# A decoder layer on eight cores: float32 mixer projections, a convolution as taps off TensorE, one tile of routing weights, and another call order

## The edit

The seven projections of the mixer in each block (k, v, q, input gate, decay, output gate, output) are single float32 products of the weights as they were loaded, so the splitting of these weights and of x, the silu output and the gated output is gone. The convolution runs as one scaled copy on ACT (with the bias) and three multiply-adds on DVE for each of two chunks of 128 channels. The three layer norms go through their statistics tile by tile, and x is loaded tile by tile. Hidden rows of the routed experts are reordered so that every tile of 128 holds 16 rows of each expert; one tile of routing weights, made by a transpose, then serves all 11. The constants come as float16 and are widened by ACT. The last four routed tiles of block 1 are weighed and rounded on DVE and not on GpSimd. The idle matmuls at the start are two, and others stand between steps of block 1. The order of calls is new on every engine: block 0 runs further ahead of block 1.

```diff
+            def first_tap(i, c):
+
                 act.wait_ge(*xt_ps.at(i, 1))
-                act.activation(both(xt_h[i]), bank_a[i][:, :], ACT.Copy).then_inc(xt_high.sem, 1)
...
+                act.wait_ge(conv_bias_scaled, 1)
+                n = CONV * c + CONV - 1
+                act.activation(conv[i][:, c, :], bank_a[i][:, c * TOK:(c + 1) * TOK], ACT.Identity, scale=convw[:, n:n + 1],
+                               bias=conv_bias_x[:, c:c + 1]).then_inc(conv_first.sem, 1)
+
+            def keep_x(i, c):
+                act.wait_ge(*xt_ps.at(i, 1))
+                act.activation(x_kept[i][:, c, :], bank_a[i][:, c * TOK:(c + 1) * TOK], ACT.Copy).then_inc(xt_kept.sem, 1)
...
+            def across(out, w, x, i, ready):
+
+                for k in range(KC):
+                    pe.wait_ge(*ready.at(i, k + 1))
                     for c in range(KC):
-                        ins = pe.transpose(b[:, c * TOK + t * P:c * TOK + (t + 1) * P], src[:, t, c * P:(c + 1) * P], ident)
+                        ins = pe.matmul(out[:, c * TOK:(c + 1) * TOK], w[:, k, tile(c)], x[i][:, k, :], start=k == 0 and c == 0,
+                                        stop=k == KC - 1, skip_group_check=True)
                 return ins
...
-            def across(out, pair, x):
-
-                for c in range(KC):
-                    ins = product(out[:, c * TOK:(c + 1) * TOK], chunks(pair, tile(c)), chunks(x, slice(0, TOK)))
-                return ins
...
+            def warm(bank, n):
+
+                for _ in range(n):
+                    pe.matmul(bank[:, :], idle[:, 0:P], idle[:, :], start=True, stop=True, skip_group_check=True)
...
             def turn_weights(i):
-                pe.wait_ge(*route.at(i, 20))
-                psum = bank_d[i][0:16, 0:128].bitcast(F16)
+
+                pe.wait_ge(consts_ready, 1)
+                pe.wait_ge(*route.at(i, 18))
                 for t in range(TT):
-                    ins = pe.transpose(psum[:, t * P:(t + 1) * P], whl[i][:, t, :], ident16[:, :])
-                ins.then_inc(wt_ps.sem, 1)
-
-            def spread_weights(i, n):
-
-                if n == 0:
-                    pe.wait_ge(router_loaded, 16)
-                    pe.wait_ge(*wt_kept.at(i, 1))
-                else:
-                    pe.wait_ge(*wx_kept.at(i, n))
-                for k in range(2 * n, min(2 * n + 2, FTR)):
-                    ins = pe.matmul(bank_d[i][:, (k % 2) * TOK:(k % 2 + 1) * TOK], wsel[:, k, :], wt[i][:, :],
-                                    start=True, stop=True, skip_group_check=True)
+                    ins = pe.transpose(bank_d[i][:, t * P:(t + 1) * P], wts_x[i][:, t, :], ident)
                 ins.then_inc(wx_ps.sem, 1)
...
-            keep_clock(0)
-            keep_clock(1)
+            turn_x(0)
             keep_clock(2)
-            keep_clock(3)
-            keep_clock(4)
...
+            def convolve(i, c, tap):
+
+                if tap == 1:
+                    dve.wait_ge(*xt_kept.at(i, c + 1))
+                    dve.wait_ge(*conv_first.at(i, c + 1))
+                else:
+                    dve.wait_ge(conv_tap[i][c], tap - 1)
+                src = x_kept[i][:, c, :].rearrange("p (b s) -> p b s", s=SEQ)[:, :, 0:SEQ - tap]
+                out = conv[i][:, c, :].rearrange("p (b s) -> p b s", s=SEQ)[:, :, tap:]
+                n = CONV * c + CONV - 1 - tap
+                dve.scalar_tensor_tensor(out, src, convw[:, n:n + 1], out, ALU.mult, ALU.add).then_inc(conv_tap[i][c], 1)
...
+            def weigh_last(i, k):
+                dve.wait_ge(*up_done.at(i, k + 1))
+                dve.wait_ge(*wx_kept.at(i, 1))
+                dve.wait_ge(*hid_high.at(i, k - 1))
+                dve.wait_ge(*hid_low_at(i, k - 1))
+                dve.tensor_tensor(ff_w[k % 2][i], ff_u[k % UPS][i], wx[i], ALU.mult).then_inc(weighted_last, 1)
```

More of the change, by code:

```diff
@@ L126, in build @@
         half_bias = sb("half_bias", [P, 6])
-        taps = [sb(f"taps_{p}", [P, TAPS], F16) for p in "hl"]
-        diag = [sb(f"diag_{p}", [P, TAPS, P], F16) for p in "hl"]
-        halves = sb("halves", [P, P + KVH * SEQ], F16)
+        conv_bias_x = sb("conv_bias_x", [P, KC])
+        halves = sb("halves", [P, 344 + KVH], F16)
         ident16 = halves[:, 0:P]
-        kmask = halves[:, P:].rearrange("p (h s) -> p h s", h=KVH)
-        wsel = sb("wsel", [2 * EXPERTS, FTR, P], F16)
+        kmask = sb("kmask", [P, KVH, SEQ], F16)
         power = sb("power", [P, TT])
@@ L157, in build @@
         lmax, lneg, lsum, lrec = (each(n, [P, TT]) for n in ("lmax", "lneg", "lsum", "lrec"))
-        lexp, prb, pm, wts = (each(n, [P, TT, EXPERTS]) for n in ("lexp", "prb", "pm", "wts"))
+        lexp, prb, pm = (each(n, [P, TT, EXPERTS]) for n in ("lexp", "prb", "pm"))
         gs = each("gs", [P, TT, 4])
@@ L195, in build @@
         q_s = shaped(part(3072, 512), by_chunk, c=KC)
-        kvt = shaped(part(3584, 512), by_chunk, c=KC)
+        kvt, conv = (shaped(part(3584, 512), by_chunk, c=KC) for _ in range(2))
         gam_t = part(4096, 512)
+        x_kept = shaped(part(512, 512), by_chunk, c=KC)
         r_x = shaped(part(4608, 512), by_tile, t=TT)
@@ L332, in load_weight @@
                     split(sp, n - STAGES)
[L333 to L339, removed]
+                elif n - STAGES == WRT:
+                    sp.wait_ge(route_high, 1)
+                    sp.wait_ge(route_low, 1)
                 sp.dma_start(stage[n % STAGES][:, 0:src.shape[1]], src).then_inc(stage_loaded[n % STAGES], 16)
@@ L353, in store_y @@
                 sp.dma_start(y_blocks[i, :, t, :], x2[i][:, t, :]).then_inc(y_stored, 16)
[L355 to L358, removed]
+            load_x(0, 0)
+            load_early(WROUTE)
+            load_x(0, 1)
+            load_halves()
+            load_x(1, 1)
+            load_maxsel(0)
+            load_x(1, 0)
+            load_small()
+            load_early(WK)
             load_early(WV)
-            load_early(WK)
+            load_ctx(0)
+            load_early(WQ)
+            load_ctx(1)
             load_early(WIG)
[L362 to L365, removed]
-            load_early(WOG)
[L367 to L377, removed]
+            load_weight(5)
+            load_weight(4)
+            load_early(WOUT)
+            load_maxsel(1)
+            load_weight(6)
+            load_early(WOG)
+            load_weight(7)
+            load_weight(8)
+            load_weight(9)
+            store_y(0, 0)
+            store_y(0, 1)
+            store_y(1, 0)
+            store_y(1, 1)
             sp.wait_ge(y_stored, 16 * BLOCKS * TT)
@@ L433, in _ @@
                 pool.memset(vblk[i][:, :, :, :], 0.0).then_inc(filled, 1)
-            FULL = 3 + 2 * BLOCKS
+            FULL = 2 + 2 * BLOCKS
             pool.wait_ge(filled, FULL)
-            for n, ones in enumerate((ones2[0:1, :], ones2[32:33, :])):
-                pool.memset(ones, SX).then_inc(filled, 1)
-                pool.wait_ge(filled, FULL + n + 1)
             for i in range(BLOCKS):
@@ L524, in weight_high, with widen_consts, widen_mask @@
                 act.activation(loads[n][1][:, lo:hi], stage[n % STAGES][:, lo:hi], ACT.Copy, scale=SW).then_inc(weights_rounded, 1)
+            def widen_consts():
+                act.wait_ge(halves_loaded, 16)
+                act.activation(consts[:, :], halves[:, 0:344], ACT.Copy).then_inc(consts_ready, 1)
+            def widen_mask():
+                act.wait_ge(halves_loaded, 16)
+                act.activation(kmask[:, :, :], halves[:, 344:].unsqueeze(2).broadcast_to([P, KVH, SEQ]), ACT.Copy).then_inc(kmask_ready, 1)
             def halve_biases():
@@ L711, in _ @@
-            silu_high(0)
-            early_high(6)
+            widen_consts()
+            scale_conv_bias()
+            widen_mask()
+            keep_x(0, 0)
+            keep_x(0, 1)
+            first_tap(0, 0)
+            first_tap(0, 1)
+            router_high()
+            key_squares(0)
+            keep_x(1, 0)
+            first_tap(1, 0)
+            conv_activation(0, 0)
+            first_tap(1, 1)
+            keep_x(1, 1)
+            keep_queries(0)
+            query_squares(0)
@@ L756, in _ @@
-            weight_high(7)
-            queries_high(0, 1)
-            weight_high(8)
+            keep_out(0, 0)
+            weight_high(8)
+            keep_out(0, 1)
+            weight_high(9)
+            weight_high(10)
+            decay_gate(1, 1)
+            output_gate(1, 0)
+            queries_high(0, 0)
+            output_gate(1, 1)
+            keep_mem(1, 0)
+            mem_squares(1)
+            keep_mem(1, 1)
+            keys_transposed(1)
+            queries_high(0, 1)
@@ L776, in _ @@
+            h_transposed(0)
+            keep_out(1, 1)
+            expert_tanh(0, 0)
+            keys_again(1)
+            expert_tanh(0, 1)
+            router_exp(0)
+            expert_high(0, 0)
+            expert_high(0, 1)
+            expert_tanh(0, 2)
+            expert_tanh(0, 3)
```

(190 more changed lines are left out.)

1074 lines of the change are left out of this document (439 added, 635 removed).

## The computation

```python
def mixer(x, Wq, Wk, Wv, Wo, conv_w, conv_b, Wig, b_ig, Wog, b_og, Wg, b_g, gn_w, gn_b, mn_w, mn_b):
    x_conv = _causal_depthwise_conv(x, conv_w, conv_b)      # 4 taps, then silu
    q = _l2norm((x @ Wq.T).reshape(Bq, Tq, N_HEADS, HEAD_DIM))
    k = _l2norm((x @ Wk.T).reshape(Bq, Tq, N_HEADS, HEAD_DIM))
    v = (x @ Wv.T).reshape(Bq, Tq, N_HEADS, HEAD_DIM)
    input_gate = jax.nn.sigmoid(x_conv @ Wig.T + b_ig).reshape(Bq, Tq, N_HEADS, HEAD_DIM)
    gamma = jax.nn.sigmoid(x_conv @ Wg.T + b_g).reshape(Bq, Tq, N_HEADS, 1)
    _, mem = jax.lax.associative_scan(scan_op, (aterm, input_gate * k * v), axis=1)
    out = _group_norm(_group_norm(mem, mn_w, mn_b) * q, gn_w, gn_b)
    return out * jax.nn.sigmoid(x_conv @ Wog.T + b_og) @ Wo.T

x = x + mixer(layernorm(x), ...)
x = x + cross_attention(layernorm(x), ctx_512, ctx_512)    # 32 query heads, 8 key heads of 8
x = x + ffn(layernorm(x), ...)   # 8 experts of 176, top 2 within the 2 best of 4 groups, and a shared one of 352
```

## Baseline

| what | us |
|---|---|
| time, median of 3 (lowest to highest) | 167.81 (167.39 to 168.2) |
| time of the profiled execution | 167.99 |
| span of its slowest core | 166.2 |
| TensorE busy in the span | 147.1 (89%) |
| DVE busy | 114.0 (69%) |
| ACT busy | 88.2 (53%) |
| GpSimd busy | 44.7 (27%) |
| chain that ended last: TensorE, DVE | 70%, 21% |

### Profiler output for the unedited kernel

How to read it: one execution, slowest core, us unless ns; L and a number is a source line. 1 busy time by engine, 2 the same in 40 slices (tenths; PEclk the granted TensorE clock), 3 DMA queues, 4 the chain that set the end, 5 groups by cost and what they waited for, 6 DMA issues and landing times.

```text
span 166.2 us, 3298 instructions; the slowest of 8 cores (164.5 to 166.2 us)
## 1 busy us (share of the span) xinstructions
PE 147.1 (89%) x1122; PEld 104.1 (63%) x1122; DVE 114.0 (69%) x299; ACT 88.2 (53%) x187; POOL 44.7 (27%) x77
## 2 busy tenths in 40 slices
PE   6999999999975665999795997699999999999972
PEld 2457797878764521544252484578878888788841
DVE  1557869879888699559897579977777644242521
ACT  3336757878532598158877246226653353454440
POOL 7101000100200110010001003248364752676870
PEclk9999999999996985559999599999999999999999
DMA  5895526995000000003300000000000000000001
GB/s 96 224 288 101 128 97 164 293 264 168 2 4 0 0 0 0 0 0 83 144 0 0 4 0 0 0 0 4 0 2 6 2 4 0 32 32 4 0 0 63
DMA packets 4667, 9.17 MB, mean 55 GB/s; under 512 B 1755, under 2 KB 3068, under 8 KB 4652
## 3 DMA queue, kind: packets, MB, share of 16 engines
q1 hardware_dynamic: 4652, 8.98, 19.8%
HBM read 8.45 MB, written 0.52 MB: 54 GB/s over the span
## 4 chain that ended last, share of the span: by engine, by line
PE 70%; DVE 21%; issue 4%; POOL 2%; ACT 1%; DVEq 0%; POOLq 0%; ACTq 0%
PE bank_b L878 16%; PE bank_a L878 11%; PE bank_c L1167 10%; PE bank_d L1023 7%; PE bank_b L912 3%; PE bank_c L987 2%; DVE mx L1612 2%; PE bank_a L969 2%; PE bank_d L1144 2%; PE bank_b L1087 2%; PE bank_a L1087 2%; PE bank_d L969 2%; PE bank_c L878 2%; DVE work L1421 1%; PE bank_d L1058 1%
## 5 line engine op out<-in xcount | busy, mean ns | idle before, releaser
L425 POOL TENSOR_TENSOR work<-work 128x256 f16<-128x256 f32 x28 | 19.8, 712 | 29.6 <-ACT work L691 29.5
L1167 PE MATMUL bank_c<-wfd_h,work 128*128 128x256 f16 x112 | 19.7, 273 | 1.1 <-POOL work L425 1.1
L385 POOL TENSOR_TENSOR rs<-ve,power 128x2 f32<-128x2 f32 x6 | 4.2, 693 | 50.3 <-DVE ve L1434 50.3
L691 ACT ACTIVATE work<-work 128x256 f16<-128x256 f32 x28 | 11.6, 413 | 11.1 <-PE bank_c L1167 9.0
L416 POOL TENSOR_TENSOR work<-work 128x256 f32<-128x256 f32 x22 | 15.8, 727 | 4.9 <-ACT work L673 3.6
L1167 PE MATMUL bank_c<-wfd_l,work 128*128 128x256 f16 x56 | 15.3, 273 | 0.0
L1023 PE MATMUL bank_d<-idle 128*128 128x512 f16 x44 | 13.1, 450 | 1.3 <-POOL power L429 1.3
L1710 DVE SCALAR_TENSOR_TENSOR work<-work,bank_b 128x256 f32<-128x256 f32 x14 | 5.9, 419 | 11.7 <-ACT work L680 11.7
L1167 PEld LDWEIGHTS bank_c<-wfd_h,work 128*128 128x128 f16 x112 | 10.2, 98 | 3.8 <-issue 2.3
L878 PE MATMUL bank_b<-work,wfg_h 128*128 128x256 f16 x56 | 11.2, 283 | 1.2 <-DVE work L1721 0.8
L878 PE MATMUL bank_a<-work,wfg_h 128*128 128x256 f16 x56 | 10.7, 273 | 1.5 <-DVE work L1721 1.5
(11 more groups left out here) (234 smaller groups left out, 391.8 us busy)
## 6 DMA issues: line engine op xcount, KB each, us to landing
stage<-in_wfg SPq DMA_DIRECT2D x2, 896.0 KB, 8.4
stage<-in_wfu SPq DMA_DIRECT2D x2, 896.0 KB, 9.7
stage<-in_wfd SPq DMA_DIRECT2D x2, 896.0 KB, 7.0
stage<-in_wqkv SPq DMA_DIRECT2D x3, 256.0 KB, 4.8
x_in<-in_x SPq DMA_DIRECT2D x2, 256.0 KB, 4.9
out_y<-x SPq DMA_DIRECT2D x4, 128.0 KB, 1.7
stage<-in_wgate SPq DMA_DIRECT2D x1, 272.0 KB, 5.8
ctxs<-in_ctx SPq DMA_DIRECT2D x4, 64.0 KB, 6.3
```

Of the source, the lines that this page charges most:

```text
L425: pool.tensor_tensor(hid_l[k % 2][i], src, hid_h[k % 2][i], ALU.subtract).then_inc(hid_low.sem, 1)
L691: act.activation(hid_h[k % 2][i], src, ACT.Copy).then_inc(hid_high.sem, 1)
L1167: ins = pe.matmul(bank_c[i][:, t * DM:(t + 1) * DM], l[:, tile(t)], r[:, k, :], start=k == 0 and t == 0 and n == 0, stop=k == FT - 1 and n ...
```

## Forecast, written ahead of the run

TensorE was taken to set the time from 10 to 36 us and from 107 us to the end, chains through DVE from 50 to 107 us. 167.8 - 12.8 - 4 + 2 = 153.0 us, range 145 to 161 us.

## On the chip

Run time went down by 11.2%.

The changed kernel took 149.05 us (148.37 to 149.81) against 167.78 us before: a ratio of 0.8885, with a 95% interval of 0.8826 to 0.8943. The profiled execution took 148.48 us; its slowest core spans 146.7 us. Some executions of a program on all 8 cores are some per cent slower at a lower granted clock, whatever the kernel, and the ratios and their intervals leave those out.

What follows compares the result with a forecast made beforehand.

Steps and rivals of the forecast that it cites:

- The step of 4 us for order and clock: Block 0's first expert matmuls beside block 1's mixer and attention fill some of the low-clock 50 to 70 us: 4 us off.
- The step of 12.8 us for smaller work: TensorE's path loses convolution 5.5 us, starting idle matmuls 1.7 us, projections 3.2 us and routing-weight spreading 2.4 us.
- the idle matmuls before the first projection: TensorE's start, between turning x and the first projection: they only bridge the splitting of weights; 1.7 us off.
- A float32 projection was priced at 1.08 us: Mixer projections on TensorE: four float32 matmuls take 1.08 us against 1.31 us, so 14 projections gain 3.2 us.
- The rival that the prediction named for the slower side: Mixer projections: float32 matmuls take twice the centering ones' time, 15 us more, order gains nothing: 172 us; slower 0.04.
- the convolution (5.5 us): TensorE's path in both blocks: two chunks of 1.37 and 1.40 us in each leave it, 5.5 us off.
- The 22 selector matmuls: Spreading of routing weights on TensorE: 22 matmuls at 1.31/12 us each go, 2.4 us off.
- The 2 us for the start: Start without its idle matmuls, where the clock may be low: 2 us added back.
- DVE's taps: Convolution on DVE: 12 taps of some 0.4 us add about 5 us, but the low halves that go are more.

## Review

### Why the total was near and its terms were not

The prediction was 153 us: 12.8 us off for TensorE's smaller work, 4 us off for the new order and the clock together, 2 us on for a slow start. The kernel took 149.05 us, 18.7 us less than before. The direction and the range held. The split didn't, and that the total came so near was in part luck: a term that was some 10 us too small stood beside one that was 6 us or more too large.

**The main cause is the new order of calls.** With the changed operations in the old order, and idle matmuls in the gaps so that the granted clock stayed at 0.989 to 1.000, the kernel took 159.42 us. The new order brings it to 149.05 us: 10.4 us, more than half of the gain. The three steps, each line on top of the one above it: the ratio to the kernel before that is reached, and what the step adds in us of its 167.8 us:

| step | ratio | us |
|---|---|---|
| kernel before, gaps filled with idle matmuls (full clock) | 0.9774 | -3.8 |
| and the changed operations, old order | 0.9501 | -4.6 |
| and the new order (the changed kernel) | 0.8885 | -10.3 |

The intervals are 0.004, 0.002 and 0.006 to each side, so the order is clearly the largest term. The clock's and the operations' terms aren't told apart in size, and they depend on which comes first: the changed operations in the old order without filled gaps took 165.59 us (0.9846), 2.6 us off, and filling the gaps then gave 5.8 us. The last step also holds what else goes with the new order, the start with two idle matmuls and the fewer idle matmuls behind it. The new order with the old operations was not run, and neither was the new order on one engine alone.

**How the order gives its time.** In the old order both blocks run through mixer and attention side by side. From 60 to 110 us DVE is 82 to 93% busy and TensorE 81 to 91%, with waits for DVE and ACT in between; then the experts fill TensorE while DVE has room. The new order lets block 0 run ahead. Its first expert matmul starts at 71.7 us and not at 89.6 us, and block 1's attention runs between block 0's expert tiles, where its waits for DVE and ACT are covered: DVE is 91 to 98% busy from 50 to 90 us with TensorE at 89 to 96%, and from 90 to 110 us TensorE is at 99 and 100%. On the slowest cores, TensorE's busy time without its idle matmuls (each counted from its start to the next matmul's) and the rest of the span, which is waiting or idle matmuls:

| kernel | useful busy us | rest of the span, us |
|---|---|---|
| kernel before, gaps filled | 146.3 - 18.0 = 128.3 | 162.4 - 128.3 = 34.1 |
| changed operations, old order, gaps filled | 142.7 - 18.9 = 123.8 | 157.7 - 123.8 = 33.9 |
| changed kernel | 128.9 - 4.2 = 124.7 | 146.7 - 124.7 = 22.0 |

So the operations took work off TensorE and left the waiting as it was, and the order took 11.9 us of waiting and no work (the 0.9 us more of work is less than what its slow start added). The Trainium skill, page "Perfetto Trace Analysis", section "Optimization Strategy", says that where the most contended engine changes over time, interleaving those regimes can help; this pair of kernels agrees.

**The step of 4 us for order and clock was too small.** It measured 3.8 + 10.3 = 14.1 us. The prediction had named the mechanism, block 0's experts beside block 1's work in a stretch with low clock (granted 0.83 from 50 to 60 us and 0.56 from 60 to 70 us in the kernel before). It then sized it by guess. The profile before had a bound: TensorE idle for 19.1 of 166.2 us, 13 us of idle matmuls counted as busy (8.4 us of them at the start), and a stretch from about 61 to 75 us at half clock.

**The step of 12.8 us for smaller work was too large.** Of it, 1.7 us are the idle matmuls before the first projection, which the kernels in the old order keep. The other 11.1 us measured 4.6 us at full clock (2.6 us without it). Two errors lie in it.

- A float32 projection was priced at 1.08 us, half of the time of eight centering records. But a float32 call with 256 columns leaves two records, so eight records are four calls, one projection's worth. The projection took 1.73 us in the changed kernel, 0.42 us more than three float16 products and not 0.2 us less. For 14 of them that is 5.9 us more of TensorE's work, where the prediction took off 3.2 us. The rival that the prediction named for the slower side was twice its price, 2.16 us; 1.73 us is nearer to that than to 1.08 us, but the rival's outcome, a slower kernel, did not come. The Trainium skill, page "FP8 and Floating Point Precision", section "TensorE Precision Notes", gives true float32 as four passes through the array. The trace agrees: 1.73 us / 4 calls = 0.43 us, four times the 1.31 us / 12 = 0.109 us of a float16 matmul.
- The terms in the mixer were added up as if TensorE alone set its time. It was nearly full there, but other engines ran just behind it. With the projections at their old length in the old order with filled gaps, 5.0 us of TensorE's work were gone before block 0's output norm was spread, and that point came 0.7 us sooner, at 48.0 us and not 48.7 us on core 3. Waits for DVE and ACT of 0.3 to 0.7 us each took the place of the work, and a lower clock from 20 to 30 us took 1.6 us. Cores whose clock stayed full spanned about 2 us less over the whole kernel, 154.4 to 154.5 us against 156.1 to 157.0 us. So the 5.9 us of longer projections cost about 2 us, and giving them back gained nothing in the kernel's time, as the clock fell.

What the changed operations did give came late. To the spread of block 0's output norm nothing was gained, 48.7 us (core 3) against 48.65 us in the kernel before: the convolution (5.5 us) was gone from TensorE, and twelve longer projections (5.0 us) and six more idle matmuls (1.3 us) were in. From the first expert matmul to the end of the span the filled kernel before took 162.4 - 90.1 = 72.3 us; with the changed operations in the same order it was 157.7 - 89.6 = 68.1 us, 4.2 us less. The 22 selector matmuls, which four transposes replace, are 2.4 us of that by their count. The rest, 1.8 us, would be the end, where the products of the last five tiles moved from GpSimd (0.64 to 0.72 us each) to DVE (0.42 us each); this part is argued from the rows and was not run alone.

**The 2 us for the start were right in kind and a little small.** The first projection took 3.78 us where a later one took 1.73 us, 2.05 us more, after a wait of 1.07 us for its weights; the next transposes and projection took 0.85 and 2.11 us, 0.8 us more than at full clock. The 1.7 us of idle matmuls did go: the first projection starts at 10.13 us and not at 11.84 us. But it ends at 13.9 us, and with the idle matmuls kept (changed operations, old order, filled gaps) it ended at 12.7 us.

**DVE's taps did no harm that shows.** Twelve multiply-adds of 0.47 us came, 5.7 us, and the low halves went: DVE's busy time is 112.7 us, before 114.0 us. No run took the taps alone.

Left open: what the idle matmuls of block 1 are worth in the changed kernel (without them the median was 156.2 us, but the clock was also low in a stretch that they can't reach), and how the convolution's 5.5 us would have counted alone.

### What to carry to other kernels

Before adding up what leaves the busiest engine, ask how far behind the next one is: here 5.9 us of TensorE's work in the mixer were worth about 2 us at full clock, and nothing in the kernel's time. Where two blocks share engines that take turns at being the limit, letting one run ahead by a whole stage can be worth more than cheaper operations (here 10.3 us against 4.6 us), and a profile with one engine full in each stage and another in the next is the sign. Count records against calls before pricing a matmul of another type, and compare orders at the same clock, by filling gaps. An edit that takes work out can lower the clock too, so compare cores whose clock stayed full before calling the work free.

### What the runs showed of the hardware that was not expected

- The granted clock in the profile's rows is 1.00 from 10 to 14 us of the changed kernel, yet its first projection took 3.78 us, 2.2 times the 1.73 us of a later one, after a start in which TensorE was almost idle. By the durations it ran at the lower level, 1.2 GHz. In this stretch the durations are to be believed over the clock column.
- 23 idle matmuls of 512 columns in waits that were there anyway, with no useful work changed, made the kernel before 2.3% faster (0.9774).
- Shorter matmuls lost clock. In the old order with filled gaps, the granted clock from 20 to 30 us was 1.00 on all eight cores; with the projections at 1.31 us and not 1.73 us, and nothing else changed, it was 0.83 on seven of them. In the changed kernel the same edit came with 0.83 at 40 to 50 us on core 3, and on core 6 with half, 50 to 60 us:

```profile
50.00:60.00 10.00, 10.00 (x33) 4.62 (x32) 6.14 (x15) 5.26 (x13) 0.62 (x1) 0.50 0.00 0
```
